# A cross-attention decoder on eight cores: a rearranged last part of the FFN, its norm on one engine, and a new order of work

**Profile.** One profiled execution on the slowest core, in us unless ns is written; L12 is line 12 of the kernel. 1 busy time (PEld: TensorE's weight loads), 2 busy tenths in 40 slices (PEclk: granted clock), 3 DMA queues, 4 the chain that ended last, 5 costly groups with the idle time before them and its releaser, 6 DMA issues.

```text
span 440.7 us, 9110 instructions; the slowest of 8 cores (437.7 to 440.7 us)
## 1 busy us (share of the span) xinstructions
PE 423.1 (96%) x3184; PEld 394.5 (90%) x3184; DVE 321.0 (73%) x772; ACT 304.4 (69%) x777; POOL 130.6 (30%) x167
## 2 busy tenths in 40 slices
PE   6999999999999999999999999889999999999992
PEld 6999998999998999999899999889889889899872
DVE  2798876688777689797999889978998636331226
ACT  3579776687776597988787886988889753322241
POOL 0134022202223053226250245440562354221002
PEclk9999999999999999999999999999999999999998
DMA  7934421051331076507460665054651541000002
GB/s 218 300 105 148 142 97 49 22 194 50 103 135 32 22 179 174 150 20 201 115 160 0 165 197 131 1 144 145 144 176 55 186 141 45 1 1 1 0 1 95
DMA packets 18029, 46.75 MB, mean 106 GB/s; under 512 B 2752, under 2 KB 3520, under 8 KB 17984
## 3 DMA queue, kind: packets, MB, share of 16 engines
q1 hardware_dynamic: 17984, 46.17, 36.0%
HBM read 32.53 MB, written 1.05 MB: 76 GB/s over the span
## 4 chain that ended last, share of the span: by engine, by line
PE 87%; DVE 7%; ACT 3%; DMA 2%; issue 2%; SPq 0%; ACTq 0%; DVEq 0%
PE job L285 50%; PE out L817 9%; PE probsT L654 8%; PE scores L285 5%; PE probsT L285 4%; PE scores L794 4%; PE scores L772 3%; PE job L654 2%; DMA stage<-in_w 2%; ACT probs L949 1%; DVE pT_lo L1221 1%; DVE scores L1208 1%; DVE x L1312 1%; DVE x L1302 1%; DVE region L1163 0%
## 5 line engine op out<-in xcount | busy, mean ns | idle before, releaser
L285 PE MATMUL job<-region,ring 128*128 128x256 f32 x960 | 126.4, 285 | 2.1 <-DVE ring L1029 2.1
L285 PEld LDWEIGHTS job<-region,ring 128*128 128x128 f32 x960 | 118.8, 191 | 4.1 <-DVE ring L1029 2.4
L1032 POOL TENSOR_TENSOR ring<-stage,ring 128x1024 fp32r<-128x1024 f32 x25 | 60.0, 2406 | 87.8 <-ACT ring L889 76.2
L1221 DVE TENSOR_TENSOR pT_lo<-probsT,pT_hi 128x512 fp32r<-128x512 f32 x96 | 65.3, 684 | 12.4 <-ACT pT_hi L958 11.9
L958 ACT ACTIVATE pT_hi<-probsT 128x512 fp32r<-128x512 f32 x96 | 57.1, 599 | 20.5 <-PE probsT L654 16.4
L949 ACT ACTIVATE probs<-scores,neg_max 128x256 f32<-128x256 f32 x128 | 59.6, 478 | 5.7 <-DVE neg_max L1208 2.7
L654 PE MATMUL probsT<-ident,probs 128*128 128x128 f32 x384 | 56.8, 273 | 0.0
L817 PE MATMUL out<-pT_hi,region 128*128 128x256 f32 x192 | 54.3, 305 | 1.1 <-DVE pT_lo L1221 1.1
L1208 DVE CUSTOM_DVE_ANT_0 scores<-scores,mask_add 128x256 f32<-128x256 f32 x128 | 51.5, 443 | 0.9 <-PE scores L794 0.8
L285 PE MATMUL job<-ring,region 128*128 128x256 f32 x384 | 51.5, 285 | 0.0
L817 PE MATMUL out<-pT_lo,region 128*128 128x256 f32 x192 | 49.8, 282 | 0.0
(11 more groups left out here) (145 smaller groups left out, 753.3 us busy)
## 6 DMA issues: line engine op xcount, KB each, us to landing
stage<-in_w SPq DMA_DIRECT2D x47, 512.0 KB, 4.1
pack<-nat SPq DMA_DIRECT2D x96, 128.0 KB, 2.4
rows_sb<-in_rows SPq DMA_DIRECT2D x3, 768.0 KB, 6.7
stage<-in_acts SPq DMA_DIRECT2D x4, 512.0 KB, 4.5
rows_sb<-in_acts SPq DMA_DIRECT2D x2, 512.0 KB, 11.3
x<-in_x SPq DMA_DIRECT2D x2, 512.0 KB, 11.5
out<-x SPq DMA_DIRECT2D x4, 256.0 KB, 2.0
rows_sb<-in_w SPq DMA_DIRECT2D x1, 512.0 KB, 10.4
```

The source lines that it names most:

```text
L285: mm = pe.matmul(out, lhs[a], rhs[b], start=first and n == 0, stop=last and n == 2)
L1032: ins = eng.tensor_tensor(lo[:, rest], raw[:, rest], hi[:, rest], ALU.subtract)
L1221: dve.tensor_tensor(pT[1][:, g % 2, :, :], two(probsT_ps[g % 2]), pT[0][:, g % 2, :, :], ALU.subtract).then_inc(s_pT_lo, 1)
```

**Starting point.**

| what | before |
|---|---|
| measured time, median of 3 (range) | 441.56 us (441.31 to 441.96) |
| the profiled execution's own time | 442.46 us |
| its span, slowest of 8 cores (the others) | 440.7 us (437.7 to 439.0) |
| TensorE matmul busy | 423.1 us (96%) |
| VectorE, ScalarE, GpSimd busy | 321.0, 304.4, 130.6 us |
| granted TensorE clock, mean of each core | 0.994 to 0.997 |
| first projection matmul starts | 10.82 us |
| low part of the piece `xT0`, which `q0a` reads, done on VectorE | 14.82 us |
| last VectorE instruction ends (437.47 plus 0.75) | 438.22 us |

**Task.**

```python
def decoder_layer(x, ctx):                     # x, ctx: 16 x 256 x 512, f32
    # layer 0: cross attention, 16 heads of 64, RMS norm ahead, residual
    n = x * rsqrt(mean(x * x) + 1e-6) * norm_w
    x = x + attention(n @ wq, ctx @ wk, ctx @ wv) @ wo
    # layer 1: 16 heads of 32, masks, biases
    x = layernorm(x + mha_self(x, tgt_mask), ln1)
    x = layernorm(x + mha_cross(x, ctx, src_mask), ln2)
    h = relu(x @ w1.T + b1)                    # 512 -> 2048
    return layernorm(x + h @ w2.T + b2, ln3)   # 2048 -> 512
```

**Modification.**

- The output matmuls of the last three FFN units (13, 14, 15) do all three first tiles, then all three second tiles; before it was the last two units. The projections `h14b h15a h15b` now stand ahead of `y13`.
- Hidden parts have four places for units 10 and up: the two in `pT` and two in a free part of `region`.
- The very last group (unit 15, second tile) is computed in two halves of 256 columns, the second into another bank. VectorE's first addition takes the whole first bank (its other half holds the sum of the units before), its second one the half in the other bank; the statistics are taken of each half.
- Both tiles' last norms run on VectorE, with ScalarE giving the square root only; GpSimd's two operations and ScalarE's scaling are gone.
- `PLAN` is a new order throughout, with other pieces on VectorE and GpSimd, and the small load `cols` is third instead of fifth. In the first lines the dummy blocks `f0 f1` stand ahead of `k0a` on TensorE, and `f3` behind `v0b`.

```diff
-FIRST_LOADS = "p0 p1 p2 p3 cols p4 x0 p5 p6 p7 x1"
+FIRST_LOADS = "p0 p1 cols p2 p3 p4 x0 p5 p6 p7 x1"
...
+LAST_SPLIT = 3
...
-k0a rms0 f0 *cT0 *k0 f1 *q0 *xT0 k0b *v0 f2 q0a sumsq0 q0b f3 *xT1 v0a v0b
-s0 *cT1 q1a
-s1 rms1 *k1 e0 q1b e1 k1a sumsq1 k1b t0
...
+*cT0 *k0 f0 f1 *q0 *xT0 k0a k0b *v0 rms0 rms1 f2 q0a sumsq0 q0b v0a *xT1 v0b f3
+s0 *cT1 *k1
+s1 sumsq1 q1a e0 q1b k1a e1 t0 k1b
...
-s93 out14 h0b res.ffn0 a90 e93 a91
-s94 t92 wo14.0 +w1.3 e94 m15.0 h1a t93
-s95 *w2.2 h1b e95 h2a t94 *w2.3 *w1.5 a92 h2b +w2.6 t95 inv15 *w2.5 a93 wo14.1 rep15 a94 +w1.4
+s93 out14 h0b a90 e93 a91
+s94 t92 wo14.0
+s95 +w2.2 e94 m15.0 h1a *w1.3 e95 t93 h1b +w1.5 t94 *w2.3 a92 h2a h2b t95 +w2.6 inv15 wo14.1 a93 *w2.5 m15.1 a94
 y0
...
-y9 h12a h12b
 y10
-y11 h13a h13b ln4.center
-y12 h14a
-y13 h14b h15a h15b ln4.rsqrt ln4.scale
-y14
-y15 ln5.stats ln5.center ln5.rsqrt ln5.scale
...
+y9 ln4.center h12a h12b
 y10
+y11 h13a h13b
+y12 h14a h14b h15a h15b
+y13
+y14 ln4.rsqrt ln4.scale ln5.stats res.ffn1 ln5.center ln5.rsqrt ln5.scale
+y15
...
+        spare = region[:, 0:S_W].rearrange("p (n m c t) -> p n m c t", n=2, m=2, c=CU)
+
+        def hidden_place(m):
+
+            if m < EARLY:
+                return "early", m % 2
+            return "spare" if m >= NG + 2 and m % 4 >= 2 else "pT", m % 2
+
+        def hidden_before(m):
+            return max((n for n in range(m) if hidden_place(n) == hidden_place(m)), default=None)

         def hidden_parts(m):
-            return [early[:, part, m] if m < EARLY else pT[part][:, m % 2] for part in range(2)]
+            places = {"early": [early[:, part, m % 2] for part in range(2)],
+                      "pT": [pT[part][:, m % 2] for part in range(2)],
+                      "spare": [spare[:, part, m % 2] for part in range(2)]}
+            return places[hidden_place(m)[0]]
...
             def ffn_tile(n, t):
+
                 b, g = divmod(n, NG)
                 wt = weights(("w2", g))
-                for c in range(CU):
-                    mm = matmul3(pe, y_ps[b][t][:, :], [s[:, c, t * P:(t + 1) * P] for s in hidden_parts(n)],
-                                 [s[:, c, :] for s in wt], g == 0 and c == 0, g == NG - 1 and c == CU - 1)
+                last = n == 2 * NG - 1 and t == TB - 1
+                for bank, cols in ((y_ps[b][t], slice(0, D // 2)), (out_ps[0], slice(D // 2, D))) if last else (
+                        (y_ps[b][t], slice(0, D)),):
+                    for c in range(CU):
+                        mm = matmul3(pe, bank[:, cols], [s[:, c, t * P:(t + 1) * P] for s in hidden_parts(n)],
+                                     [s[:, c, cols] for s in wt], (g == 0 or bank is out_ps[0]) and c == 0,
+                                     g == NG - 1 and c == CU - 1)
+                    if last and bank is not out_ps[0]:
+                        mm.then_inc(s_y_half, 1)
                 mm.then_inc(s_y, 1)

             def ffn_out(n):
...
                         pe.wait_ge(s_exp, NH)
                     else:
                         pe.wait_ge(s_pT_lo, NH)
-                if n == 2 * NG - 2:
+                if n >= 2 * NG - LAST_SPLIT:
                     ffn_tile(n, 0)
-                elif n == 2 * NG - 1:
-                    ffn_tile(n, 0)
-                    for m in (n - 1, n):
-                        ffn_tile(m, 1)
+                    if n == 2 * NG - 1:
+                        pe.wait_ge(s_merged, CU * NI)
+                        for m in range(2 * NG - LAST_SPLIT, 2 * NG):
+                            ffn_tile(m, 1)
...
-                        act.wait_ge(s_y, 2 * (m - 1))
+                        before = hidden_before(m)
+                        if before is None:
+                            act.wait_ge(s_job, JOB[("h", NG - 1)] + 1)
+                        else:
+                            act.wait_ge(s_y, TB * (before + 1))
...
-                    act.wait_ge(s_last, t * (LAST_OPS + 1) + 1)
+                    act.wait_ge(s_last, t * LAST_OPS + 1)
                     act.activation(root[:, t:t + 1], ve[:, t:t + 1], ACT.Sqrt, scale=-2.0).then_inc(s_sqrt, 1)
-                    if t == 0:
-                        act.wait_ge(s_last, LAST_OPS + 1)
-                        y = X[ln_batch(k)][:, 0, :]
-                        act.activation(y, y, ACT.Identity, bias=shift[:, 0:1], scale=rs[:, 0:1]).then_inc(s_normed, 1)
...
-            def finish_first_tile(k):
-
-                y = X[ln_batch(k)][:, 0, :]
-                wait_rows(pool, SA + k // 2)
-                pool.wait_ge(s_normed, 1)
-                pool.tensor_tensor(y, y, ln_row(k, 1), ALU.mult).then_inc(s_last_gain, 1)
-                pool.wait_ge(s_last_gain, 1)
-                pool.tensor_tensor(y, y, ln_row(k, 2), ALU.add).then_inc(s_last_shift, 1)
-
...
             def add_ffn(b, t):
-                dve.wait_ge(s_y, TB * ((b + 1) * NG - 1) + t + 1 if b == 0 else TB * (2 * NG - 1 + t))
+                dve.wait_ge(s_y, TB * (NG - 1) + t + 1 if b == 0 else TB * 2 * NG - LAST_SPLIT)
                 dve.tensor_tensor(X[b][:, t, :], X[b][:, t, :], y_ps[b][t][:, :], ALU.add).then_inc(s_yadd, 1)
                 dve.wait_ge(s_yadd, TB * b + t + 1)

...
                     ins = dve.bn_aggr(mv[:, t, :], stats[:, t, :])
                 ins.then_inc(s_stats, 1)

+            def add_last(y, bank, cols):
+                dve.tensor_tensor(y[:, cols], y[:, cols], bank[:, cols], ALU.add).then_inc(s_yadd, 1)
+
             def last_norm(k):

+                b = ln_batch(k)
                 wait_rows(dve, SA + k // 2)
                 dve.wait_ge(s_fin, TB * k)
                 for t in range(TB):
-                    y = X[ln_batch(k)][:, t, :]
-                    add_ffn(ln_batch(k), t)
-                    dve.bn_stats(stats[:, t, :], y).then_inc(s_bn, 1)
-                    dve.wait_ge(s_bn, TB * k + t + 1)
-                    dve.bn_aggr(mv[:, t, :], stats[:, t, :]).then_inc(s_stats, 1)
+                    y = X[b][:, t, :]
+                    if t == 0:
+                        add_ffn(b, t)
+                        dve.bn_stats(stats[:, t, :], y).then_inc(s_bn, 1)
+                    else:
+                        dve.wait_ge(s_y_half, 1)
+                        add_last(y, y_ps[b][t], slice(0, D))
+                        dve.wait_ge(s_yadd, TB * b + t + 1)
+                        dve.bn_stats(stats[:, 0, :], y[:, 0:D // 2]).then_inc(s_bn, 1)
+                        dve.wait_ge(s_y, TB * 2 * NG)
+                        add_last(y, out_ps[0], slice(D // 2, D))
+                        dve.wait_ge(s_yadd, TB * b + t + 2)
+                        dve.bn_stats(stats[:, 1, :], y[:, D // 2:D]).then_inc(s_bn, 1)
+                    dve.wait_ge(s_bn, TB * k + 1 + 2 * t)
+                    dve.bn_aggr(mv[:, t, :], stats[:, 0:t + 1, :]).then_inc(s_stats, 1)
                     dve.wait_ge(s_stats, k + t + 1)
-                    chain = chain_on(dve, s_last, t * (LAST_OPS + 1))
+                    chain = chain_on(dve, s_last, t * LAST_OPS)
                     v, r, h = ve[:, t:t + 1], rs[:, t:t + 1], ntmp[:, t:t + 1]
                     chain(dve.tensor_scalar(v, mv[:, t, 1:2], LN_EPS, -0.5, ALU.add, ALU.mult))
-                    if t == TB - 1:
-                        dve.scalar_tensor_tensor(out=y, in0=y, scalar=mv[:, t, 0:1], in1=ln_row(k, 1),
-                                                 op0=ALU.subtract, op1=ALU.mult).then_inc(s_center, 1)
+                    dve.scalar_tensor_tensor(out=y, in0=y, scalar=mv[:, t, 0:1], in1=ln_row(k, 1),
+                                             op0=ALU.subtract, op1=ALU.mult).then_inc(s_center, 1)
                     dve.wait_ge(s_sqrt, t + 1)
                     chain(dve.reciprocal(r, root[:, t:t + 1]))
                     chain(dve.scalar_tensor_tensor(out=h, in0=r, scalar=r, in1=v, op0=ALU.mult, op1=ALU.mult))
                     chain(dve.scalar_tensor_tensor(out=r, in0=h, scalar=1.5, in1=r, op0=ALU.add, op1=ALU.mult))
-                    if t == 0:
-                        dve.scalar_tensor_tensor(out=shift[:, 0:1], in0=mv[:, 0, 0:1], scalar=-1.0, in1=r,
-                                                 op0=ALU.mult, op1=ALU.mult).then_inc(s_last, 1)
-                dve.wait_ge(s_center, k + 1)
-                dve.scalar_tensor_tensor(out=y, in0=y, scalar=r, in1=ln_row(k, 2),
-                                         op0=ALU.mult, op1=ALU.add).then_inc(s_fin, 1)
+                    dve.wait_ge(s_center, k + t + 1)
+                    dve.scalar_tensor_tensor(out=y, in0=y, scalar=r, in1=ln_row(k, 2),
+                                             op0=ALU.mult, op1=ALU.add).then_inc(s_fin, 1)
```

More of the change, by code:

```diff
@@ L68 @@
 FILL = 6
-FIRST_LOADS = "p0 p1 p2 p3 cols p4 x0 p5 p6 p7 x1"
+FIRST_LOADS = "p0 p1 cols p2 p3 p4 x0 p5 p6 p7 x1"
 PLAN = """
-k0a rms0 f0 *cT0 *k0 f1 *q0 *xT0 k0b *v0 f2 q0a sumsq0 q0b f3 *xT1 v0a v0b
-s0 *cT1 q1a
-s1 rms1 *k1 e0 q1b e1 k1a sumsq1 k1b t0
-s2
[L89 to L93, removed]
-s8
```

(145 more changed lines are left out.)

**Effect.** Faster: a run takes 1.3% less time than it did.

| | before | after |
|---|---|---|
| median of 4 runs (range) | 441.72 us (441.31 to 441.96) | 435.16 us (435.00 to 439.15) |
| ratio, with 95% interval | | 0.9871 (0.9822 to 0.9920) |
| span of the slowest core in the profiled execution | 440.7 us | 437.4 us |
| median span of the eight cores in it | 438.6 us | 433.1 us |
| the same, medians over 69 executions of before and 5 of after: median core, slowest core | 438.80, 440.70 us | 432.65, 433.50 us |

The account below looks back on a forecast made before the run. It took TensorE to bound the kernel, its matmuls busy for 96% of the span. From 441.56 us it took 1.2 (opening) and 1.9 (tail), middle 0: 438.46, say 438.4 us, 8 times in 10 between 436.5 and 440.5.

Parts of the forecast that it names:

- the tail: Last FFN units to the kernel's end: 1.9 us gained, from 1.0 - 0.1 + 1.1 + 0.4 - 0.5.
- the middle: Between opening and tail: TensorE's largest remaining waits, 2.8 us in four places; counted 0, uncertain by about 1.5 us.
- the opening: First projection: two dummy blocks, 0.66 and 0.62 us, leave the chain for TensorE's waiting time ahead of `k0a`; 1.2 us gained.
- The wait for unit 15's low part: Tail: two first tiles instead of one cover the making of that low part, so TensorE's 1.00 us wait goes.
- The column split: Tail: computing the last group in two column halves adds about 0.1 us of matmul.
- VectorE behind the last matmul: Tail, 5.0 us before: idle GpSimd gives back 0.8 and 0.3 us, earlier start 0.4, halves cost some 0.5 us more.
- The rival: New order leaves TensorE waiting for softmax or low parts; four waits cost 4.8 us, giving 443.2 us; chance of slower 0.06.

**Why the prediction was wrong in size.**

I forecast 438.4 us, between 436.5 and 440.5; it was 435.16 us. The direction was right and the tail nearly so. The step that failed is the middle, "I count 0": that the new order between the opening and the tail neither wins nor loses.

**The main cause of the measured gain** is the new order of the work between the first scores and the FFN. It made that part 3.4 us shorter on a middle core, of 5.9 us in all; the rearranged tail gave 2.3 us and the opening 0.2 us. The kernel's time, that of the slowest core, agrees: with the order of layer 1 alone it took 439.81 us, ratio 0.9942 (2.6 us less); with that of layer 0, the first loads and the dummy blocks alone 440.51 us, ratio 0.9967 (1.4 us less, of which the blocks alone give 1.3 us); with the tail alone 440.54 us, ratio 0.9955 (2.0 us less). The three add up to 1.36%, and the whole change measured 1.29%: within the intervals of about 0.2 points each (0.5 for the whole) they are independent.

**The middle, forecast 0 plus or minus 1.5 us, measured 3.4 us on a middle core** (0.9 in layer 0, 1.1 and 1.4 in layer 1). I had sized what an order could win by the one line of the table of waits that stood out, 2.8 us of waits for exponentials in four places, and set it at nothing because new waits might take their place; no row stood behind that. In the second half of layer 1 that line is what fell: from start to start, the three pieces of work behind which these waits lay (two groups of transposes and an attention product) became 1.4, 0.5 and 0.9 us shorter, and 1.3 us came back, mostly in pieces of 0.3 to 0.4 us. In layer 0 and in the first half of layer 1 no line of the table shows the gain: there TensorE's idle time was 0.1 and 0.6 us before and 0.0 and 0.8 us after, and the same matmuls were busy for 0.9 and 1.3 us less (core 5). The ends of matmuls are modelled, so short waits may be hidden in that busy time. TensorE at 96% busy looked full, while part of it could be saved by order alone.

**Which part of the order does it stays open.** Shown is where the gain lies, and that layer 0, layer 1 as a whole and the second half of layer 1 gain each by itself. Not shown is one mechanism. Three exponentials placed ahead of copies in ScalarE's queue removed waits there and brought as much back beside them: the second half of layer 1 (s62 to s89) took 80.12 us against 80.24 us. Moving the low part of one weight piece (`k7`) from VectorE to GpSimd (80.57 us) was spoiled by a collision of the two engines, and making that of another (`v6`) on VectorE cost 0.67 us in the old order. One candidate was not tested: what stands next to what on TensorE. Half a projection took 1.51 us behind a group of four transposes and 1.44 us behind another projection or an attention product, and an attention product 0.56 and 0.48 us, so a new order changes the sum without any wait. I take the gain for the sum of many placements; that is argued, not shown.

**The opening, forecast 1.2 us on every core, measured 0.2 us on a middle core.** The step was that the two dummy blocks lie on the chain ahead of `q0a` and would move into idle time. I had read it off core 6, the slowest of the profiled execution, where TensorE waited until 10.82 us for `k0`. On such late cores it holds: without a gap, the time from the first matmul of `k0a` to that of `q0a` is 4.87 us in the old order and 3.61 to 3.65 us with the blocks ahead. On cores whose operands come early it fails: on core 4 those of `k0a` are there at 8.22 us, 0.8 us behind the end of the warm-up, so the blocks now delay `k0a` by 1 us (8.22 to 9.28 us), and `q0a` waits for the low part of `xT0` anyway (13.48 before, 13.95 us after).

The kernel's time is that of the slowest core, and so the term came out nearly whole: with the blocks moved alone the slowest core came 1.05 us nearer to the middle one (1.90 to 0.85 us above it, from 440.70 and 439.65 against 438.80 us), and the kernel gained 1.3 us, ratio 0.9971.

I had also left out that the blocks keep TensorE busy. On some late cores, 5 of 64, TensorE idled for over 2 us ahead of `k0a` and the granted clock then fell to 0.50, which cost 1.6 us; with the blocks ahead it fell on none of 24 in the opening. How the 1.05 us divide between the shorter chain and the clock is not measured, but the clock is not all of it: in at least 22 of the 47 executions of before in which the slowest core was over 1.5 us late, its mean clock (0.995 to 0.997) shows no drop. The page "TensorE: Matmul & The Clock Gate" of the Trainium skill, section "Part 1: The HAM clock gate", has it that TensorE's clock is gated by its own recent activity and that idleness halves it; the trace agrees, with 0.50 from 12 to 14 us behind idle time from 8 to 10 us.

**The tail, forecast 1.9 us, measured 2.3 us, on all eight cores alike.** By terms, on core 4:
- The wait for unit 15's low part, forecast 1.0 us: the time from y0 to the last group's start fell from 85.67 to 84.37 us, 1.3 us. The idle time printed by the trace counts from a modelled end and is smaller than what goes from start to start.
- The column split, forecast 0.1 us more: 1.52 to 1.59 us.
- VectorE behind the last matmul, forecast 1.0 us less (1.1 for the two stretched operations, 0.4 for the earlier start, less 0.5 for the halves): 5.30 to 4.27 us, 1.03 us less. The stretched ones went from 1.03 to 0.75 and from 1.03 to 0.22 us once GpSimd did nothing. The page "SBUF — State Buffer" of the Trainium skill, section "Who interferes with whom", says that VectorE shares a port pair with GpSimd, that a VectorE operation with two inputs from SBUF contends with a GpSimd operation that reads it, and that in a two-port mode whoever issues first has the pair for the whole instruction while the other blocks. The runs agree for VectorE operations with two tensors from SBUF (these two) and for one with a single tensor (`mask_add`, below), which ended 0.15 us behind GpSimd's; in which mode it ran no run shows.

**The rival** that I named, new waits of TensorE in the middle, came only singly: one attention product now waits for a low part for 0.8 us, but no stretch of after is longer. The new order met one bad case: with `xT1` landing at 18.85 us one core lost 4.8 us in layer 0, 1.5 us of it by a clock of 0.50 behind the wait, and its execution took 439.15 us. Whether the old order would have borne such a load better is not shown.

**What to carry to other kernels.**

When a change brings a new order of work, don't size it by the few waits that a table names: read the start of the same piece of work in both traces, stage by stage and on all cores, and you see within 0.1 us where time goes. A table of waits shows only idle time; order can also shorten what counts as busy. In a program whose time is that of its slowest core, look at how far that core lies from the middle one, take the chain to be shortened from that core, and put filler work into the idle time ahead of the first operands rather than behind: that took it out of the late cores' chain, and their clock did not fall. Before a single edit is held against a theory, look whether it has moved a GpSimd operation onto a VectorE one: that undid two of my experiments.

**What the runs showed of the hardware that I had not expected.**

- A VectorE operation with one input of 128x256 (`mask_add`) took 0.29 us by itself, 1.96 us when started 0.58 us into a GpSimd operation of 2.39 us, and 2.41 us when started 0.13 us into one of 2.38 us: it ended 0.15 us behind GpSimd's. When it started 0.05 us ahead of GpSimd's, it took 0.29 us and GpSimd's 2.49 us. Which of the two starts first decides which one pays.
- After 2.1 to 2.6 us of idle time TensorE's granted clock fell to 0.50 not at once but 1.2 to 1.6 us into the next work, on 5 of 64 cores; another core with a like idle time (core 6 of before, idle for 2.14 us until 10.82 us) kept 1.00. Core 0 of after fell to 0.50 at 22.7 us, 0.2 us behind an idle time of 1.37 us.
- TensorE matmuls took longer behind a group of four 128x128 transposes than behind other matmuls: half a projection 1.51 against 1.44 us, an attention product 0.56 against 0.48 us, from start to start.
- In one execution of before `k0a`, which waits for the first loads, started at 8.2 us on one core and at 10.8 us on another, so the start varies by 2.6 us between cores, while each later stretch of it varies by at most 0.6 us.
